# A macaron block on one Trainium2 core: another order in the attention stage, low weight halves on VectorE, 79 tiles, results in 4 KB runs

## The diff under test

There are six edits. In attention, TensorE does the queries before the mix and the router before the projection, ScalarE takes the queries before the mixed weights and splits the front's high half after them, and VectorE's combine for the next group is split among the rotations. All low weight halves are written by VectorE, interleaved with the one-hots, straight from the raw weights; ScalarE's second scaling is gone. The loops run 79 tiles (`RUN`) where they ran 80; the arrays keep 80. `y_dram` is laid out with a token's four results side by side, so one read of 128 tokens has runs of 4 KB per partition where it had four of 1 KB; `sidx` follows.

```diff
+RUN = TILES
 TILES = -(-TILES // (2 * UNROLL)) * (2 * UNROLL)
...
-LO_AT = SUMS_AT + 3
+LO_EVERY = 4
...
-    y_v = y_dram[0:TOP_K * TOKENS, :].rearrange("(k i p) d -> p k i d", k=TOP_K, p=P)
+    y_v = y_dram[0:TOP_K * TOKENS, :].rearrange("(i p k) d -> p i (k d)", k=TOP_K, p=P)
...
-                for j in range(TILES):
+                for j in range(RUN):
...
-                    sp.dma_start(buf[i % ring], y_v[:, :, i, :]).then_inc(ffn[f]["y_back"][i % ring], 16)
+                    sp.dma_start(buf[i % ring].rearrange("p k d -> p (k d)"), y_v[:, i, :]).then_inc(ffn[f]["y_back"][i % ring], 16)
...
-            def weights_lo(g):
-                for e in range(g * WB, g * WB + POOL_E[g]):
-                    pool.wait_ge(w_scaled, sum(POOL_E[:g]) + e % WB + 1)
-                    nc.gpsimd.tensor_tensor(w16[:, e, WE:2 * WE], raw_places[e], w16[:, e, 0:WE],
-                                            ALU.subtract).then_inc(w_lo, 1)
...
-                    for g in range(NG):
-                        weights_lo(g)
...
-                    b, n = divmod(e - STEP_E, WB)
-                    if e >= STEP_E and n < POOL_E[b]:
-                        act.wait_ge(w_lo, sum(POOL_E[:b]) + n + 1)
-                    elif e >= STEP_E:
-                        act.wait_ge(w_lo_dve, b + 1)
+                    if e >= STEP_E:
+                        act.wait_ge(w_lo, e - STEP_E + 1)
                     nc.scalar.activation(w16[:, e, 0:WE], raw_places[e], ACT.Copy,
                                          scale=wscale[:, e:e + 1]).then_inc(w_hi, 1)
-                    if e % WB < POOL_E[g]:
-                        act.wait_ge(w_hi, e + 1)
-                        nc.scalar.activation(raw_places[e], raw_places[e], ACT.Copy,
-                                             scale=wscale[:, e:e + 1]).then_inc(w_scaled, 1)
...
                         take_xnT(front, g - 1, 0, 1)
-                        split_hi(front, g - 1, front_slot(g - 1))
                     if g < NG:
-                        mix_weights(s, g)
                         for c in range(C):
                             act.wait_ge(s["q_ps"], C * g + c + 1)
+                            if g >= 1:
+                                act.wait_ge(s["o_ps"], GT * g)
                             nc.scalar.activation(qT[:, c, :], bank[5 + c][:, :], ACT.Identity,
                                                  bias=pwt("bq")[:, c:c + 1]).then_inc(s["qT"], 1)
+                        mix_weights(s, g)
                     if g >= 1:
+                        split_hi(front, g - 1, front_slot(g - 1))
                         store_xn(front, g - 1)
...
+                        queries(s, g)
                         mix(s, g)
-                        queries(s, g)
-                        project(s, g)
                     if g >= 1:
                         pe.wait_ge(s["amix"], min(g + 1, NG))
                         router(front, g - 1, 4, 1)
+                    if g < NG:
+                        project(s, g)
...
-            def weights_lo(g):
-                e = (g + 1) * WB - 1
+            def weights_lo(e):
                 dve.wait_ge(w_hi, e + 1)
                 V.scalar_tensor_tensor(w16[:, e, WE:2 * WE], raw_places[e], wscale[:, e:e + 1], w16[:, e, 0:WE],
-                                       ALU.mult, ALU.subtract).then_inc(w_lo_dve, 1)
+                                       ALU.mult, ALU.subtract).then_inc(w_lo, 1)
...
                     scales(1)
-                    weights_lo(0)
+                    for e in range(STEP_E):
+                        weights_lo(e)
...
-                    if first and n == LO_AT:
-                        weights_lo(2)
+                    if first and n % LO_EVERY == STEP_E and n // LO_EVERY + STEP_E < EXPERTS:
+                        weights_lo(n // LO_EVERY + STEP_E)
...
-            def combine_two(before, i):
+            def combine_two(before, i, choices=range(TOP_K), after=None):
...
                 for g in range(NG):
+                    after = None
                     for t in range(GT):
                         rotate(s, g, t)
+                        if t < 2 and g + 1 < NG:
+                            after = combine_two(before, (g + 1) * GT, range(2 * t, 2 * t + 2), after)
                     norms_of(s, g)
                     if g + 1 < NG:
-                        combine_two(before, (g + 1) * GT)
+                        after = combine_two(before, (g + 1) * GT + 2, range(TOP_K - 1))
                     mixed(s, g)
                     if g + 1 < NG:
-                        combine_two(before, (g + 1) * GT + 2)
+                        combine_two(before, (g + 1) * GT + 2, range(TOP_K - 1, TOP_K), after)
                         twice_normalised(s, g + 1)
```

More of the change, by code:

```diff
@@ L64 @@
 SUMS_AT = GRAMS_AT + GRAMS // 4
-LO_AT = SUMS_AT + 3
+LO_EVERY = 4
 BEFORE_STORES = (4, 7, 10, 13)
-POOL_E = [WB - 1] * (NG - 1) + [WB]
-POOL_ALL = sum(POOL_E)
 STEP_E = 2
@@ L267, in macaron_kernel @@
             sem, ("table_set", "bias_split", "bias_stored", "bias_rows", "ones_set"))
-        w_grams, w_diag, w_sums, w_scales, w_hi, w_scaled, w_lo, w_lo_dve = map(
-            sem, ("w_grams", "w_diag", "w_sums", "w_scales", "w_hi", "w_scaled", "w_lo", "w_lo_dve"))
+        w_grams, w_diag, w_sums, w_scales, w_hi, w_lo = map(
+            sem, ("w_grams", "w_diag", "w_sums", "w_scales", "w_hi", "w_lo"))
         x_in = [sem(f"x_in{g}") for g in range(NG)]
@@ L316, in _ @@
             sp.wait_ge(w_hi, EXPERTS)
-            sp.wait_ge(w_lo, POOL_ALL)
+            sp.wait_ge(w_lo, EXPERTS)
             sp.dma_start(win[:, :, :], w_in).then_inc(attw_in, 16)
@@ L324, in _ @@
                 for u in range(UNROLL):
-                    sp.wait_ge(ffn[f]["scattered"][u], 16 * TILES // UNROLL)
+                    sp.wait_ge(ffn[f]["scattered"][u], 16 * ((RUN - u + UNROLL - 1) // UNROLL))
                 for i in range(NT):
@@ L387, in tile_loop @@
                 pool.wait_ge(s["sidx"], 1)
-                for j in range(TILES):
-                    if j + UNROLL < TILES:
+                for j in range(RUN):
+                    if j + UNROLL < RUN:
                         gather(s, j + UNROLL)
@@ L392, in tile_loop @@
                         scatter(s, j - LATE)
-                for j in range(TILES - LATE, TILES):
+                for j in range(RUN - LATE, RUN):
                     scatter(s, j)
@@ L545, in tile_loop @@
                 take_cols(s, 0, expert_of)
-                for j in range(TILES + 3):
-                    if j < TILES:
+                for j in range(RUN + 3):
+                    if j < RUN:
                         sigmoid(s, j)
-                    if 2 <= j < TILES + 2:
+                    if 2 <= j < RUN + 2:
                         hidden_hi(s, j - 2)
@@ L552, in tile_loop @@
                         take_y(s, j - 3)
-                    if j + 1 < TILES:
+                    if j + 1 < RUN:
                         take_cols(s, j + 1, expert_of)
@@ L788, in tile_loop @@
                 if first:
-                    pe.wait_ge(w_lo, POOL_ALL)
-                    pe.wait_ge(w_lo_dve, NG - 1)
+                    pe.wait_ge(w_lo, EXPERTS)
                     pe.wait_ge(table_set, 1)
                     pe.wait_ge(bias_rows, 32)
-                for j in range(TILES + 3):
-                    if j < TILES:
+                for j in range(RUN + 3):
+                    if j < RUN:
                         gate_up(s, j, expert_of(j))
-                    if 2 <= j < TILES + 2:
+                    if 2 <= j < RUN + 2:
                         turn_h(s, j - 2)
@@ L1111, in routing @@
                         scales(2)
-                        weights_lo(1)
                     if first and n == SUMS_AT:
@@ L1151, in routing @@
                 V.tensor_scalar(gidx[:, :], csum, -1.0, 0.0, ALU.add, ALU.max).then_inc(s["gidx"], 1)
-                step(V.tensor_scalar(ksum, codes[:, 1, :], 0.0, float(TOKENS), ALU.is_gt, ALU.mult))
+                step(V.tensor_scalar(ksum, codes[:, 0, :], 0.0, float(1 - TOP_K), ALU.is_gt, ALU.mult))
                 step(V.scalar_tensor_tensor(ppres, csum, 0.0, const("spare1"), ALU.is_equal, ALU.mult))
-                for k in (2, 3):
-                    step(V.tensor_scalar(codes[:, k, :], codes[:, k, :], 0.0, float(k * TOKENS), ALU.is_gt, ALU.mult))
+                for k in (1, 2):
+                    step(V.tensor_scalar(codes[:, k, :], codes[:, k, :], 0.0, float(k + 1 - TOP_K), ALU.is_gt, ALU.mult))
+                settled()
+                step(V.tensor_tensor(ksum, ksum, codes[:, 1, :], ALU.add))
+                step(V.scalar_tensor_tensor(ppres, csum, float(TOP_K), ppres, ALU.mult, ALU.add))
                 settled()
                 step(V.tensor_tensor(ksum, ksum, codes[:, 2, :], ALU.add))
-                step(V.tensor_tensor(ppres, ppres, csum, ALU.add))
-                settled()
```

(13 more changed lines are left out.)

## The program it belongs to

```python
x = x + 0.5 * _L0_ffn_ref(_layernorm(x), router_weight, router_bias, gate_up_proj, ...)
x = x + _L0_attn_ref(_layernorm(x), W_in, b_in, W_out, b_out, gamma, beta)
x = x + 0.5 * _L0_ffn_ref(_layernorm(x), ...)          # same weights as the first

# _L0_ffn_ref: 16 experts, the best 4 of each token
logits = x @ router_weight.T + router_bias
top_val, top_idx = jax.lax.top_k(logits, 4);  top_val = softmax(top_val)
gate, up = clipped halves of x @ gate_up_proj[e] + gate_up_proj_bias[e]
out_e = ((up + 1.0) * gate * sigmoid(1.702 * gate)) @ down_proj[e] + down_proj_bias[e]
out = sum over the 4 experts of top_val * out_e

# _L0_attn_ref
Q, K, V = split(_layernorm(X, gamma, beta) @ W_in + b_in);  K, V = rotary(K), rotary(V)
A = 0.5 * sum over tokens of (K / |K|) * (V / |V|) + 0.5       # one row per sequence
Y = (A[:, None, :] * Q) @ W_out + b_out + X
```

## Baseline

| what | us |
|---|---|
| median of three executions | 790.6 (789.87 to 793.53) |
| the profiled execution, its own time | 793.38 |
| its span in the trace | 791.3 |
| VectorE busy, 46 to 135 us (first routing) | 84.5 of 89.0 |
| GpSimd busy, 46 to 135 us | 42.7 |
| the 512-element sum (L1065) in the second routing | 0.69 |
| two one-hots of VectorE in turn, undisturbed (at 120 us) | 0.37 |
| a high half on ScalarE (L476) | 1.57 |
| ScalarE's second scaling of a weight (L480) | 1.57 |
| VectorE busy, 752 to 791 us (last combine) | 26.1 of 39.0 |
| DMA share, 752 to 791 us | 0.84, at 269 GB/s |
| mean granted TensorE clock, whole span | 0.849 |

### Its profile

One profiled execution on the slowest core, in us unless ns is written; L12 is line 12 of the kernel. 1 busy time (PEld: TensorE's weight loads), 2 busy tenths in 40 slices (PEclk: granted clock), 3 DMA queues, 4 the chain that ended last, 5 costly groups with the idle time before them and its releaser, 6 DMA issues.

```text
span 791.3 us, 13358 instructions
## 1 busy us (share of the span) xinstructions
PE 583.3 (74%) x3378; PEld 360.5 (46%) x3378; DVE 562.2 (71%) x1501; ACT 349.5 (44%) x849; POOL 414.3 (52%) x407
## 2 busy tenths in 40 slices
PE   0842414799999999962889887357999999999700
PEld 0842301366565566641355545123566666665400
DVE  3789999477776777745787952984777777776566
ACT  0466560355555555541554561003555555554400
POOL 0465461577777777750221231254777777777500
PEclk9975555799999999995898887557999999999955
DMA  8690001666767666637113000006686766677378
GB/s 323 221 344 6 0 0 61 130 152 153 161 149 152 154 153 154 149 93 239 58 50 106 28 0 28 27 8 127 151 156 154 155 155 155 150 157 147 94 253 277
DMA packets 131444, 103.45 MB, mean 131 GB/s; under 512 B 93942, under 2 KB 118663, under 8 KB 131376
## 3 DMA queue, kind: packets, MB, share of 16 engines
q1 hardware_dynamic: 111664, 56.30, 27.4%
q0 software_dynamic: 15488, 42.12, 21.6%
q10 hardware_dynamic: 4224, 4.19, 1.6%
HBM read 54.26 MB, written 27.34 MB: 103 GB/s over the span
## 4 chain that ended last, share of the span: by engine, by line
PE 43%; DVE 22%; POOL 11%; issue 11%; DMA 10%; ACT 2%; SPq 1%; DVEq 0%; POOLq 0%; ACTq 0%
PE bank L760 17%; PE bank L781 9%; POOL y_dram L379 6%; POOL work L372 5%; DVE work L1121 5%; PE bank L748 4%; DVE work L1124 3%; PE bank L769 3%; DMA work<-y_dram 3%; DMA work<-work 3%; DVE X L1203 3%; DMA work<-xn_dram,gidx 2%; PE bank L658 2%; PE bank L841 2%; PE bank L852 2%
## 5 line engine op out<-in xcount | busy, mean ns | idle before, releaser
L760 PE MATMUL bank<-wexp,work 128*128 x960 | 237.4, 384 | 14.2 <-DMA work<-work 14.2
L372 POOL DMA_INDIRECT work<-xn_dram,gidx x160 | 156.5, 978 | 77.3 <-issue 46.3
L379 POOL DMA_INDIRECT y_dram<-work,sidx x160 | 160.2, 1001 | 64.9 <-issue 40.2
L1172 DVE TENSOR_SCALAR work<-bank,cols 128x256 f32<-128x256 f32 x160 | 87.0, 543 | 118.8 <-ACT work L514 115.2
L514 ACT ACTIVATE work<-bank,cols 128x256 f32<-128x256 f32 x160 | 75.7, 473 | 162.0 <-ACT cols L521 88.5
L760 PEld LDWEIGHTS bank<-wexp,work 128*128 128x128 f16 x960 | 94.3, 98 | 105.8 <-issue 22.2
L781 PE MATMUL bank<-wexp,work 128*128 x960 | 133.2, 274 | 5.4 <-DVE work L1185 5.3
L748 PE MATMUL bank<-biases,pick 128*128 128x256 bf16 (+1 forms) x320 | 106.1, 331 | 6.5 <-issue 6.5
L781 PEld LDWEIGHTS bank<-wexp,work 128*128 128x128 f16 x960 | 82.6, 97 | 31.0 <-issue 8.4
L537 ACT ACTIVATE work<-bank,cols 128x256 f32<-128x256 f32 x160 | 75.8, 474 | 24.6 <-PE bank L781 9.4
L1174 DVE SCALAR_TENSOR_TENSOR work<-bank,cols,work 128x256 f32<-128x256 f32 x160 | 77.4, 484 | 5.6
(11 more groups left out here) (161 smaller groups left out, 729.8 us busy)
## 6 DMA issues: line engine op xcount, KB each, us to landing
work<-y_dram SPq DMA_DIRECT2D x22, 512.0 KB, 5.0
wexp<-in_w_exp SPq DMA_DIRECT2D x14, 768.0 KB, 9.4
yc<-y_dram SPq DMA_DIRECT2D x10, 512.0 KB, 4.9
xn_dram<-xs ACTq DMA_DIRECT2D x8, 512.0 KB, 3.2
work<-xn_dram,gidx POOLq DMA_INDIRECT x160
work<-work SPq DMA_TRANSPOSE x160, 3.3
y_dram<-work,sidx POOLq DMA_INDIRECT x160
X<-in_x SPq DMA_DIRECT2D x4, 512.0 KB, 7.0
```

The costliest lines, as they stand in the source:

```text
L372: nc.gpsimd.indirect_dma_start(out=xg[:, j % UNROLL, :], out_offset=None, in_=xn_dram, in_offset=bass.IndirectOffsetOnAxis(ap=gidx[:, j:j ...
L379: nc.gpsimd.indirect_dma_start(out=y_dram, out_offset=bass.IndirectOffsetOnAxis(ap=sidx[:, j:j + 1], axis=0), in_=yb[:, j % UNROLL, :], in ...
L760: mm = nc.tensor.matmul(acc, xT[u][:, x, c, :], expert(w, e, c * GU, GU), start=False, stop=(c == C - 1 and (x, w) == PARTS[-1]))
L1172: V.tensor_scalar(up[:, b], gu[:, HID:GU], col(T_ULIM), col(T_UNLIM), ALU.min, ALU.max).then_inc(s["up"], 1)
```

## A guess before measuring

The prediction took the stages to follow one another, with VectorE busy almost throughout the first routing and GpSimd pacing the tiles; savings of 11.5, 5, 5, 3 and 2 us sum to 26.5, hence 764 us, between 756 and 773.

## Timing with the edit

Change in run time: -2.8%.

The changed kernel took 768.65 us, the median of four executions (765.71 to 769.56), against 790.24 us for the kernel before; the ratio is 0.9717 with an interval of 0.9673 to 0.976, that is 19 to 26 us saved. In a second set of executions the medians were 766.47 and 793.22, the ratio 0.9651 (0.9612 to 0.969); the two intervals overlap. In a third set, on another chip, the kernel before took 796.05 us. Its single executions ranged from 788.15 to 796.94 us over the three sets. The profiled execution after took 765.71 us, its span 763.8; the one before was among the longer ones, so the two traces differ by 27.5 us of span, more than the medians of the first set.

What follows compares the result with a forecast made beforehand.

Steps and rivals of the forecast that it cites:

- The first routing: Routing before the first tile loop: about 34 us of VectorE stretching goes, 13 more low halves add 22.5, net about -11.5 us.
- One tile less in each loop: Both tile loops: GpSimd's gather, scatter and issue gaps make 2.55 us a tile; one tile less in each gives -5 us.
- Results in runs of 4 KB: Combines: 4 KB runs land sooner, taking most last-stage waits (about 6 us) and some of the first load: -5 us.
- Attention: Four attention groups: queries ahead of the mix save about 3 us in the last group, only 2 in the rest.
- The -2: Attention outside the last group: only 2 us saved, as the front's split and store now precede the next standard deviation.
- The strongest way to end slower: First routing: low halves wait for ScalarE's 1.57 us high halves, about 25 us, no attention or results gain: 797 us; slower 0.02.

## Afterwards

### Why the prediction was right

The prediction was 764.0 us, between 756 and 773; one set measured 768.65 and the other 766.47, both inside. The main cause of the measured gain is the end of a contention: in the first routing VectorE's small operations had been held up beside GpSimd's subtractions of the low weight halves. Shown by two runs: with the low halves moved to VectorE and nothing else changed the kernel took 780.4 us where the one before took 793.2, about half of the whole gain; and with 13 subtractions that nothing uses put back on GpSimd in the changed kernel the routing grew from 76.5 to 109.9 us and the time to 800.3.

- *The first routing: 34 us of stretching go, 22.5 us of low halves come, -11.5.* Right in mechanism, and in size: the routing fell from 89.4 to 76.6 us, -12.9. With 22.8 us for the 13 low halves that makes some 35.6 us of stretching (an estimate), and the subtractions put back on GpSimd brought 33.4. ScalarE kept ahead, as assumed: VectorE's low halves had no idle time before them, and it was ScalarE that waited, 36 us, for VectorE.
- *One tile less in each loop: -5.* It was 3.05 us a loop, -6. The step went by GpSimd's issue time per tile, and the median distance of two scatters, 2.57 us, bears that out; the other 0.5 us a loop lie in the tiles that both loops have, and their cause is open.
- *Results in runs of 4 KB: -5, most of the waits of the last stage.* Too large: 3.2 us, 2.6 of them in the last stage (with the old layout alone put back that stage took 41.9 us, with the new one 38.9 to 39.6). The reads land in 4.1 us instead of 5.0, but the waits between the combines of the last stage only fell from 6.0 to 3.6 us, and its first load is only 0.5 us quicker.
- *Attention: -3 in the last group, -2 for the rest.* The last group's 3 us came: with the old order alone put back it took 33.3 us, in the kernel with only the low halves moved, at a higher granted clock, 31.6, with the new order 28.7. The -2 did not: against the old order put back, group 0 became 1.1 us longer and the middle ones at most 0.5 us shorter, and in the kernel with only the low halves moved the old order took 114.6 us in all, no more than the new one's 114.4. The prediction feared that the split of the front's values and their store, now behind the mixed weights, would hold the next group up. The trace has that wait (2.6 us on ScalarE in group 2), but it is not what ended last: the next group's values were ready 1.1 us before TensorE came free from its projection. What took the gain is something that the prediction left out. It reckoned that VectorE's work keeps its length in the middle groups, but not that the combines, in their new place among the rotations, come ahead of the norms. They delay the norms of the middle groups by 3.7 us (16.6 us after the transposes instead of 12.9), about as much as TensorE gains behind the norms (11.3 us instead of 15.5). The lower granted clock after TensorE's wait for the norms costs both orders alike (0.88 on average over group 2 in either): in the old one the queries took 5.39 us instead of 3.60, in the new one the router 3.60 instead of 1.85.
- *The strongest way to end slower, each low half waiting for its high half, 797 us* (its terms add up to 799), did not happen; the wait ran the other way.

By stages that is -12.9, -6, -3.2 and between 0 and -4, together 22 to 26 us of the 26.5 foretold. That the sum comes so near is in part luck: the routing and the tiles gave 2.4 us more than foretold, the results and attention 3 to 7 us less. The medians show 21.6 us in one set and 26.7 in the other; single executions of one and the same kernel range over 4 to 9 us.

### What to carry to other kernels

Before giving GpSimd a share of elementwise work to spare VectorE, look at VectorE's short operations in the same stretch: if one that takes 0.3 us elsewhere takes 3 us there, GpSimd's operation is being paid for on VectorE, and 1.8 us of VectorE's own can be cheaper than 3.1 us of GpSimd's beside it. An order that moves TensorE's work into a wait gains only as long as the wait itself is not made longer: here VectorE's combines, moved ahead of the norms, took back in the middle groups what TensorE had gained. When several small changes are timed together, cut the spans at events that all traces share: two traces of the changed kernel agreed within half a microsecond in most stages, while its single executions ranged over 4 us. Look at several traces of each order, though: the old attention took 114.6 us in one and 118.4 in another.

### What was not expected of the hardware

Not every operation of VectorE is held up beside GpSimd. In the kernel with 13 unused subtractions put back on GpSimd a reduction of 512 float32 values took 0.69 us in the midst of a subtraction, and a product with one operand in PSUM 0.68, as ever, while a shift of four int32 values beside the same subtraction took 1.18 us instead of 0.17. In the timeline:

```profile
75.51 0.68 DVE L984 TENSOR_TENSOR wdiag<-bank,cst 128x512 f32<-128x512 f32 x1
75.85 3.09 POOL L363 TENSOR_TENSOR yc<-X,cst 128x1536 f16<-128x1536 f32 x1 [9.60 <-ACT wexp L484]
76.23 0.69 DVE L987 TENSOR_REDUCE wsq<-wdiag 128x4 f32<-128x512 f32 x1
...
77.79 1.18 DVE L991 TENSOR_SCALAR wint<-wtot 128x4 int32<-128x4 int32 x1
```

The subtraction (L363) lasts from 75.85 to 78.94 us. The product (L984), begun 0.3 us earlier, ends inside of it and delays neither itself nor the subtraction, which takes its 3.09 us; the reduction (L987) runs inside of it at its usual length; the shift (L991) begins inside of it and ends with it. Which operations can be put beside GpSimd's work at no cost is thus read from the trace, operation by operation.
